# A third bias-table buffer, one bias product on TensorE in every head, and moved shift transposes

### Which function is being tuned?

```python
def _L0_attn_ref(x, w_qkv, b_qkv, w_out, b_out, w1_rpe, b1_rpe, w2_rpe, b2_rpe):
    ...
    scores = jnp.einsum('bhtd,bhsd->bhts', q, k) / np.sqrt(D_HEAD)
    scores = scores + _rpe_bias(T, w1_rpe, b1_rpe, w2_rpe, b2_rpe)[None]
    attn = jax.nn.softmax(scores, axis=-1)
    out = jnp.einsum('bhts,bhsd->bhtd', attn, v)
    ...
x = x + _L0_attn_ref(_layernorm(x, axis=-1), ...)
x = x + _L0_ffn_ref(_layernorm(x, axis=-1), ...)
```

### What was edited?

The tables get a third buffer. The odd heads' pattern `MDMMDMDM` becomes `MDMPDMDM`, as in the even heads, so heads 1 to 14 all have one P step, and the bias of that step is read from the table itself, not from a short load of its own (`load_chunk_bias` goes, with its buffers). A table is now loaded three heads ahead, when the maxima, the `etab` and the P step of the head that held the buffer are done, ahead of the weights and behind the head's operands in the queue. The shift's transposes leave the exp banks for free columns in the values' banks, so the exp's scores alternate over both banks; the first product with the values of a head waits until the next head's shift is copied out. ScalarE makes the second half of the next head's `etab` ahead of the exp of a head's fourth step, not behind it.

```diff
-ETABS = 3
+TABS, ETABS = 3, 3
-BIAS_BY = ("MDMPDMDM", "MDMMDMDM")
+BIAS_BY = ("MDMPDMDM", "MDMPDMDM")
...
 def turn_of(g):
-    return g + 1 + min(HEADS - 1, (g - SHIFT_AT - 1) // KC + 1)
+    return g + 1
...
-        tables = sb("tables", [P, 2 + ETABS, TABW])
-        tab, etab = [tables[:, i, :] for i in range(2)], [tables[:, 2 + i, :] for i in range(ETABS)]
+        tables = sb("tables", [P, TABS + ETABS, TABW])
+        tab, etab = [tables[:, i, :] for i in range(TABS)], [tables[:, TABS + i, :] for i in range(ETABS)]
...
-        shift_ps = [ps[SHIFT_AT_ROW:KROWS, 4 + i, 0:QUERIES // 2].bitcast(BF16) for i in range(2)]
+        shift_ps = [ps[SHIFT_AT_ROW:KROWS, 4, 0:QUERIES // 2].bitcast(BF16)] + [
+            ps[SHIFT_AT_ROW:KROWS, 6 + (h - 1) % 2, 2 * P:2 * P + QUERIES // 2].bitcast(BF16) for h in range(1, HEADS)]
...
                 for h in range(HEADS):
-                    if 1 <= h < HEADS - 2:
-
-                        sp.wait_ge(max_done, (h + 1) * QT)
-                        sp.wait_ge(etab_made, 2 * (h + 1))
-                        load_tab(sp, h + 2)
                     if h + 3 < HEADS:
...
                         load_head(sp, h + 3)
-                    if h + 1 < HEADS and has_chunk_bias(h + 1):
-
-                        if h + 3 >= HEADS:
-                            sp.wait_ge(exp_scores, h * KC)
-                        load_chunk_bias(sp, h + 1)
+                        sp.wait_ge(max_done, (h + 1) * QT)
+                        sp.wait_ge(etab_made, 2 * (h + 1))
+                        if "P" in pattern(h):
+                            sp.wait_ge(exp_scores, h * KC + P_AT + 1)
+                        load_tab(sp, h + 3)
                     if h in WEIGHTS_LOADED:
                         load_weights(sp, *WEIGHTS_LOADED[h])
...
                 for part in range(2):
                     make_etab(0, part)
-                act.wait_ge(max_done, QT)
-                act.wait_ge(etab_made, 2)
                 load_tab(act, 2)
...
                 for g in range(STEPS + OT_COPY_AT + 1):
                     u, k = g // KC, g % KC
+                    if k == EXP_AT[1] and u + 1 < HEADS:
+                        make_etab(u + 1, 1)
                     if g < STEPS:
                         act.wait_ge(exp_scores, g + 1)
...
                         make_etab(u + 2, 0)
-                    if k == EXP_AT[1] and u + 1 < HEADS:
-                        make_etab(u + 1, 1)
...
                 users = {turn_of(g): (exp_done, g + 1) for g in range(STEPS)}
-                users.update({shift_turn(h): (shift_copied, h + 1) for h in range(HEADS)})
+                users[0] = (shift_copied, 1)
...
                     if by(g) == "P":
-                        n = chunk_bias_before(u)
-                        pe.wait_ge(chunk_loaded[n % 2], (n // 2 + 1) * 16)
-                        last = nc.tensor.matmul(exp_ps[turn_of(g) % 2], ident[:, :], chunk_bias[n % 2][:, :],
-                                                start=False, stop=True)
+                        pe.wait_ge(tab_loaded[u % TABS], (u // TABS + 1) * 16)
+                        last = nc.tensor.matmul(exp_ps[turn_of(g) % 2], ident[:, :],
+                                                tab[u % TABS][:, k * P:k * P + QUERIES], start=False, stop=True)
...
                     if k == 0 and u >= 2:
                         pe.wait_ge(norm_done, u - 1)
+                    if k == 0 and u + 1 < HEADS:
+                        pe.wait_ge(shift_copied, u + 2)
...
                 def transpose_shift(h):
-                    wait_bank(shift_turn(h))
+                    if h == 1:
+                        pe.wait_ge(v_ready, 2)
+                    if h >= 3:
+                        pe.wait_ge(norm_done, h - 2)
                     pe.wait_ge(shifts_ready, h + 1)
```

More of the change, by code:

```diff
@@ L81, in done_before @@
     return sum(by(i) == kind for i in range(g))
[L84 to L91, removed]
 def max_steps_at(g):
@@ L115, in adds_at @@
     return [] if m < FIRST_ADD else list(range(due + 1)) if m == FIRST_ADD else [due]
-def shift_turn(h):
-    return 0 if h == 0 else turn_of((h - 1) * KC + SHIFT_AT) + 1
 def build(nc, x_keys, x_queries, rpe_pack, w_pack, row_pack, w_last, w_gate, w_up, w_down, out):
@@ L184, in build @@
         rden = [sb(f"rden{i}", [P, QT]) for i in range(2)]
-        chunk_bias = rest[1:3]
         tail_rden = sb("tail_rden", [P, 2, 2])
@@ L252, in build @@
         qk_loaded = [sem(f"qk_loaded{i}") for i in range(4)]
-        tab_loaded = [sem(f"tab_loaded{i}") for i in range(2)]
-        chunk_loaded = [sem(f"chunk_loaded{i}") for i in range(2)]
+        tab_loaded = [sem(f"tab_loaded{i}") for i in range(TABS)]
         max_scores, max_done = sem("max_scores"), sem("max_done")
@@ L310, in load_tab @@
             row = bias_rows[h, 0:TABW]
[L311 to L318, removed]
+            sp.dma_start(tab[h % TABS][:, :], bass.AP(row.tensor, row.offset, [[1, P], [1, TABW]]))\
+              .then_inc(tab_loaded[h % TABS], 16)
         def load_weights(sp, i, part):
@@ L530, in make_etab @@
                     if part == 0:
-                        act.wait_ge(tab_loaded[h % 2], (h // 2 + 1) * 16)
+                        act.wait_ge(tab_loaded[h % TABS], (h // TABS + 1) * 16)
                         if h >= ETABS:
@@ L535, in make_etab @@
                     cols = slice(part * EXP_COLS, (part + 1) * EXP_COLS)
-                    nc.scalar.activation(etab[h % ETABS][:, cols], tab[h % 2][:, cols], ACT.Exp).then_inc(etab_made, 1)
+                    nc.scalar.activation(etab[h % ETABS][:, cols], tab[h % TABS][:, cols], ACT.Exp).then_inc(etab_made, 1)
                 def copy_shift(h):
                     act.wait_ge(shift_in_ps, h + 1)
-                    nc.scalar.copy(qst[h % 4][SHIFT_AT_ROW:KROWS, :], shift_ps[shift_turn(h) % 2]).then_inc(shift_copied, 1)
+                    nc.scalar.copy(qst[h % 4][SHIFT_AT_ROW:KROWS, :], shift_ps[h]).then_inc(shift_copied, 1)
                 def copy_ot(h):
@@ L689, in take_max @@
                     if q == 0:
-                        dve.wait_ge(tab_loaded[u % 2], (u // 2 + 1) * 16)
+                        dve.wait_ge(tab_loaded[u % TABS], (u // TABS + 1) * 16)
                         if u >= 2:
@@ L694, in take_max @@
                     nc.vector.tensor_tensor_reduce(
-                        out=max_ps[a % 2], in0=max_ps[a % 2], in1=tab[u % 2][:, q * P:q * P + SEQ], scale=1.0,
+                        out=max_ps[a % 2], in0=max_ps[a % 2], in1=tab[u % TABS][:, q * P:q * P + SEQ], scale=1.0,
                         scalar=-3.0e38, op0=ALU.add, op1=ALU.max, accum_out=row_max[u % 2][:, q:q + 1])\
@@ L971, in transpose_shift @@
                 def transpose_shift(h):
-                    wait_bank(shift_turn(h))
+                    if h == 1:
+                        pe.wait_ge(v_ready, 2)
+                    if h >= 3:
+                        pe.wait_ge(norm_done, h - 2)
                     pe.wait_ge(shifts_ready, h + 1)
                     for q in range(QT):
-                        last = nc.tensor.transpose(shift_ps[shift_turn(h) % 2][:, q * P:(q + 1) * P], shifts[:, q, :], identb[:, :])
+                        last = nc.tensor.transpose(shift_ps[h][:, q * P:(q + 1) * P], shifts[:, q, :], identb[:, :])
                     last.then_inc(shift_in_ps, 1)
```

### Where does the old version spend its time?

How to read it: one execution, slowest core, us unless ns; L and a number is a source line. 1 busy time by engine, 2 the same in 40 slices (tenths; PEclk the granted TensorE clock), 3 DMA queues, 4 the chain that set the end, 5 groups by cost and what they waited for, 6 DMA issues and landing times.

```text
span 206.1 us, 4968 instructions; the slowest of 8 cores (201.1 to 206.1 us)
## 1 busy us (share of the span) xinstructions
PE 186.2 (90%) x1802; PEld 114.5 (56%) x1802; DVE 175.6 (85%) x373; ACT 129.9 (63%) x239; POOL 134.6 (65%) x154
## 2 busy tenths in 40 slices
PE   5777989998999968999999999999789999999993
PEld 5554546444544433544444434445358888888883
DVE  6986799999996949499799999999996668787885
ACT  2136478996996972798898998998874123223220
POOL 8654009999999896299899999999805281800000
PEclk9999999999999995799999999999999999999999
DMA  4406936386699997429836443510000000000001
GB/s 127 148 19 149 331 70 180 138 231 155 140 213 191 201 236 222 172 52 255 235 92 196 168 113 146 186 35 0 3 0 3 0 3 0 0 0 2 3 0 51
DMA packets 8258, 23.00 MB, mean 112 GB/s; under 512 B 1066, under 2 KB 2650, under 8 KB 8234
## 3 DMA queue, kind: packets, MB, share of 16 engines
q1 hardware_dynamic: 7946, 21.74, 37.8%
q10 hardware_dynamic: 288, 0.95, 1.8%
HBM read 21.29 MB, written 1.39 MB: 110 GB/s over the span
## 4 chain that ended last, share of the span: by engine, by line
PE 47%; ACT 13%; DMA 11%; DVE 10%; issue 10%; POOL 6%; ACTq 0%; SPq 0%; DVEq 0%; POOLq 0%
DMA tables<-bias_rows 8%; ACT prob L566 8%; PE ps L967 7%; PE ps L947 7%; PE ps L1092 6%; POOL prob L442 5%; DVE ps L694 4%; PE ps L929 4%; PE ps L1079 4%; PE ps L1081 3%; PE ps L1080 3%; DMA xq<-x_queries 3%; PE ps L886 3%; DVE prob L720 2%; ACT tables L536 2%
## 5 line engine op out<-in xcount | busy, mean ns | idle before, releaser
L442 POOL TENSOR_TENSOR prob<-prob,tables 128x512 f32<-128x512 f32 x68 | 99.5, 1491 | 10.4 <-ACT prob L566 10.1
L694 DVE CUSTOM_DVE_ANT_0 ps<-ps,tables 128x1024 f32<-128x1024 f32 x64 | 77.5, 1234 | 12.1 <-DMA tables<-bias_rows 6.3
L566 ACT ACTIVATE prob<-ps 128x512 f32<-128x512 f32 x128 | 73.0, 599 | 15.6 <-PE ps L952 9.1
L947 PE MATMUL ps<-qst,kst 98*128 98x512 bf16 x128 | 49.0, 389 | 4.7 <-ACT prob L566 2.1
L720 DVE TENSOR_TENSOR prob<-prob,tables 128x512 f32<-128x512 f32 x53 | 43.9, 838 | 0.0
L929 PE MATMUL ps<-kst,qst 72*128 72x512 bf16 x128 | 38.9, 387 | 2.6 <-DVE row_max L694 2.6
L967 PE MATMUL ps<-prob,vall 128*32 128x128 f32 x1024 | 35.6, 280 | 0.1
L967 PEld LDWEIGHTS ps<-prob,vall 128*32 128x32 f32 x1024 | 26.5, 111 | 12.7 <-issue 6.5
L947 PEld LDWEIGHTS ps<-qst,kst 98*128 98x128 bf16 x128 | 12.2, 97 | 33.5 <-ACT prob L566 20.8
L536 ACT ACTIVATE tables<-tables 128x704 f32<-128x704 f32 x32 | 25.0, 783 | 1.4 <-DMA tables<-bias_rows 0.8
L590 ACT ACTIVATE prob<-ps 128x512 f32<-128x512 f32 x16 | 9.6, 598 | 25.7 <-PE ps L1081 24.0
(11 more groups left out here) (135 smaller groups left out, 195.5 us busy)
## 6 DMA issues: line engine op xcount, KB each, us to landing
tables<-bias_rows SPq DMA_DIRECT2D x15, 704.0 KB, 6.3
kst<-k_planes SPq DMA_DIRECT2D x14, 144.0 KB
rest<-bias_rows SPq DMA_DIRECT2D x7, 256.0 KB, 5.0
w_raw<-w_gate SPq DMA_DIRECT2D x2, 512.0 KB, 8.6
w_raw<-w_up SPq DMA_DIRECT2D x2, 512.0 KB, 8.4
w_raw<-w_down SPq DMA_DIRECT2D x2, 512.0 KB, 8.5
qst<-q_planes SPq DMA_DIRECT2D x42, 24.0 KB
tables<-bias_rows ACTq DMA_DIRECT2D x1, 704.0 KB, 6.0
```

The source lines that it names most:

```text
L442: pool.tensor_tensor(prob[g % PROBS][:, :], prob[g % PROBS][:, :], etab[u % ETABS][:, k * P:k * P + QUERIES], ALU.mult).then_inc(pool_mult ...
L566: nc.scalar.activation(prob[g % PROBS][:, :], exp_ps[turn_of(g) % 2], ACT.Exp).then_inc(exp_done, 1)
L694: nc.vector.tensor_tensor_reduce(out=max_ps[a % 2], in0=max_ps[a % 2], in1=tab[u % 2][:, q * P:q * P + SEQ], scale=1.0, scalar=-3.0e38, op ...
L947: last = nc.tensor.matmul(exp_ps[turn_of(g) % 2], kst[u % 4][0:KROWS, k * P:(k + 1) * P], qst[u % 4][0:KROWS, :], start=True, stop=by(g) ! ...
```

### How fast was the old version?

| | before |
|---|---|
| median of 3 runs | 204.66 us (204.18 to 206.64) |
| the profiled execution | 207.86 us; span of its slowest core 206.1 us |
| spans of the 8 cores in it | 201.1 to 206.1 us |
| busy share of the span | PE 90%, DVE 85%, POOL 65%, ACT 63% |
| chain that ended last | PE 47%, ACT 13%, DMA 11%, DVE 10%, issue 10%, POOL 6% |
| table loads (704 KB) | 6.3 us from issue to landing (median) |

### What happened to the run time?

New time over old: 1.0228, so slower.

| | before | after |
|---|---|---|
| median | 205.49 us (204.18 to 206.64, 4 runs) | 210.43 us (210.06 to 211.27, 4 runs) |
| ratio of after to before | | 1.0228, 95% interval 1.0182 to 1.0273 |
| spans of the 8 cores in the profiled execution | 201.1 to 206.1 us | 203.8 to 208.3 us |

The kernel became slower by 2.3%, where 198.7 us and a gain were forecast.

The account below looks back on a forecast made before the run. The prediction took GpSimd to set the pace of the loop over heads, with VectorE next. Gains of 3.5 us in the loop and 2.5 us from the tables took 204.66 us to 198.7 us, range 195.2 to 203.2 us.

Parts of the forecast that it names:

- GpSimd's pace: Loop over heads: GpSimd sets the pace; one multiplication fewer gives 14.5 to 14.6 us a pair, 3.5 us over seven pairs.
- TensorE's product: Odd heads: TensorE gains 0.88 us of bias product, 0.47 us of issue behind it; half of ScalarE's table runs meanwhile.
- VectorE's sum: Loop over heads: VectorE comes next after GpSimd; its 14.4 us of work leave at most 0.6 us a pair.
- the strongest rival: Follow-up theory: the first product with the values waits for the copied shift, about 0.4 us in each of 15 heads.
- The tables: Table loads: earlier release takes out most of the spread between cores, about 2.5 us of the median.
- The other side: Table loads landing late: VectorE waits some 0.5 us in most heads, about 209 us; chance of slower by over 2% 0.05.
- The sum: Whole kernel: 3.5 us from the loop and 2.5 us from the tables, together 6 us, giving 198.7 us.

### Why was the prediction wrong?

**The main cause.** The bias product that the odd heads gained went to TensorE, which had no room for it, and lies on the path that paces the changed loop. That path runs by turns through TensorE and ScalarE (TensorE may be two exp banks ahead of ScalarE and no more), and TensorE is the fuller of the two: it was busy for 14.28 of 15.08 us in a pair of heads before the change and is busy for 15.30 of 15.83 us after it. The product put its 0.86 us there in every odd head, which went from 7.01 to 7.92 us, while the even heads, which had a product already, went only from 8.07 to 7.92 us. A pair of heads grew from 15.08 to 15.83 us. With only this product added to the kernel before, the time rose by 2.5% (ratio 1.0247, 1.0175 to 1.0320), which is all that the change loses (1.0228); with it alone taken out of the change, the ratio is 1.0053 (0.9997 to 1.0108). How much of the 0.53 us that TensorE still idles in a pair comes from its turns with ScalarE was not separated by any run.

**GpSimd's pace: the first step that failed.** The forecast read "busy for 14.8 of 15.1 us" as the engine that sets the pace, and expected 14.5 to 14.6 us a pair from relieving it. The reading of the kernel before has support in its trace: the chain through that pair, on core 1, holds GpSimd for some 7 of 15.08 us, TensorE for 0.4 us and the bias product not at all. Its first head (start, us, what; POOL is GpSimd, ACT ScalarE, PE L975 the transposition of a shift on TensorE):

```profile
103.31 1.23 POOL prob L442
104.55 0.58 ACT prob L566
105.12 0.61 ACT tables L536
...
106.86 0.61 ACT prob L566
...
107.92 3.04 POOL prob L442 x2
...
111.53 0.40 PE ps L975 x4
```

The relief came too: GpSimd's busy time fell to 13.63 us. But it was worth less than the 3.5 us put down for it, and next to nothing in the later heads: with the odd heads' product left out, so that GpSimd has eight multiplications a pair and TensorE nothing more, the pair takes 15.05 us; with nine, in the change with the odd heads' pattern put back, 15.00 us. An earlier pair takes 14.69 against 14.86 us, and the whole kernel differs by 1%, about 2 us (ratios 0.9948 and 1.0053). The chain of the pair with eight multiplications still holds GpSimd for 5.2 of 15.05 us, although GpSimd is busy for only 13.10 of them: the multiplications wait for ScalarE's exp, the split of the next head's maxima waits behind them in GpSimd's order, and the shift's transposition waits for the split. The end of that chain:

```profile
115.05 1.26 POOL prob L415
116.31 0.61 POOL shifts L404
117.33 0.40 PE ps L950 x4
```

So a shorter list of multiplications did not take GpSimd off the path; no run moved the split, which would test this.

The busy shares misled because part of them is waiting. VectorE has the same instructions in a pair before and after, yet its busy time grew from 14.50 to 15.45 us with the pair. The pair before, core 1 (PE, PEld, DVE, ACT and POOL busy):

```profile
103.46:118.54 15.08, 14.28 (x172) 6.80 (x172) 14.50 (x27) 13.73 (x27) 14.81 (x14) 1.00 0.57 165
```

The instructions of VectorE and GpSimd, core 6 after, 90 to 141 us (count, then ns minimum, median, maximum):

```profile
L691 DVE TENSOR_TENSOR prob<-prob,tables x19: 684/687/1615, 91.0 to 138.5; 128x512 f32<-128x512 f32 x19
L665 DVE CUSTOM_DVE_ANT_0 ps<-ps,tables x27: 1222/1233/1267, 89.8 to 140.4; 128x1024 f32<-128x1024 f32 x27
L415 POOL TENSOR_TENSOR prob<-prob,tables x27: 1270/1772/1807, 89.3 to 140.3; 128x512 f32<-128x512 f32 x27
```

VectorE's product and GpSimd's, both of two operands in SBUF, stretch from 0.69 to 1.6 us and from 1.27 to 1.8 us; VectorE's maxima, with one operand in PSUM, keep to 1.22 to 1.27 us. The Trainium skill, page "SBUF — State Buffer", section "Who interferes with whom", says that a VectorE instruction with two SBUF inputs contends with a GpSimd instruction that reads SBUF, and that the port pair they share is an exclusive lock; these rows agree. The Trainium skill, page "Perfetto Trace Analysis", section "Identifying the Most-Contended Engine", would have the engine of the highest occupancy improved first, and takes occupancy as a fair measure of how close GpSimd is to its roofline; here GpSimd had the highest (14.81 of 15.08 us), and with one of its nine multiplications taken away the pair took 15.05 us and with all nine 15.00 us, so the measurement decides.

**TensorE's product: the step that turned the sign.** The forecast had the right price, 0.88 us and some issue behind it, and put it down as covered, by half of ScalarE's table running meanwhile and by the transposes' turn of the exp banks. TensorE's own sum was left out: 14.3 us of work and 0.88 us more are 15.2 us a pair, above the 14.5 to 14.6 us forecast and above the 15.1 us of before. Nothing on ScalarE can hide that. Measured, 0.78 us of the 0.88 us show in the pair (15.83 us with the product, 15.05 us with it left out), and the chain after holds the product in full, with the half table on ScalarE now running beside it, off the chain. ScalarE had waited up to 0.96 us for the product; it now waits 0.29 us for it and 0.74 us for the scores behind it, 1.03 us in all. That half table and the third buffer together are worth nothing there: a pair took 15.87 us in the kernel before with the product added, and 15.88 us in the change with the shift's transposes in the exp banks as before. VectorE's sum, which was to leave 0.6 us a pair, was off as well: eight maxima of 1.234 us and six products of 0.838 us are 14.9 us and not 14.4, which leaves 0.2 us.

**The shift's transposes.** The forecast gave their move no price of its own, and rightly: putting them back moved the pair from 15.83 to 15.88 us and the ratio from 1.0228 to 1.0227 (1.0123 to 1.0332). The new wait that comes with them, the first product with the values for the copied shift, was the strongest rival, and fell with that.

**The tables: right in the loop, not in the time.** VectorE's waits for tables, 6.3 us on the slowest core before, are gone after, as forecast. But the 2.5 us that this was to bring did not come: the forecast put the spread of the cores down to the tables, and they lie 4.5 us apart (203.8 to 208.3 us; 4.2 to 5.6 us over the four runs) where they lay 5.0 us apart. The four slowest cores now wait 1.8 to 2.3 us for another load, the third head's keys, as on core 1 of the change (PE's wait, us in total, times, longest):

```profile
PE ps L900 <- DMA kst<-k_planes: 2.3, 1, 2.3
```

One core of the kernel before has this wait too, 2.1 us. Issuing the third table's load later again, as before the change, did not take it away: one core had 3.6 us of it, others 2.3 to 2.8 us for the table, and the time stayed (210.82 us). In the trace of the change the spread is there early: at the transposition of the second head's shift the slowest core, core 5, is 4.3 us behind core 6 (39.62 against 35.32 us), and it is still 4.4 us behind at 140.79 us. Of this, 2.8 us were there at the transposition before, ahead of the wait for the keys. On core 1 the granted clock of TensorE, after 2.33 us of that wait and about 1 us of work, was 0.50 (the 1.2 GHz level) from 36.2 to 39.3 us. So the spread comes from the start, in part from loads; what decides which core is hit stays open.

**The other side.** The way to a slower kernel that the forecast named, at 209 us, was tables landing late at a faster pace. The time was near and the mechanism was not this one: no core of the change waits for a table. The product on TensorE was named in that sentence only as an addition.

**The sum.** Core 1 before and core 6 after, both with few waits, reach the same transposition of a shift at 81.07 and 81.01 us, and a later one, seven heads on, at 133.60 and 136.41 us; their spans are 201.1 and 203.8 us. So seven of the loop's later heads take 2.9 us more after the change, and at their ends these two cores differ by 2.7 us, where the medians differ by 4.9 us. In the earlier heads the change's longer pairs (15.28 for 14.82 us) and the table waits that it saves cancel. The remaining 2.2 us lie between the least delayed core and the slowest one; the profiled execution of before, 207.86 us, was slower than every run in its median, so the two traces cannot settle them, and they stay open.

### What carries over to other kernels?

Before an engine is given work, add that work to its own busy time in one iteration. Here 14.3 us and 0.88 us on TensorE were more than the whole pair was to take, and that could be read before any run. Where four engines are busy for nine tenths of the pace or more, the next limit stands right behind the first: the chain of the pair ran through GpSimd and ScalarE before, through TensorE and ScalarE after.

A high busy share is no measure of what relief will bring, least of all on two engines that read the same memory, where a part of it is waiting. It helps to compare iterations of one trace that differ in the work to be moved: before the change, the head with the bias product on TensorE took 8.07 us and the one without it 7.01 us. That was a warning and no proof, for the chain of the longer head ran through GpSimd and not through the product.

### What did the runs show of the hardware?

Where products of VectorE and GpSimd, both with two SBUF operands, overlap in time, one of the two is stretched, to 2.4 and 1.4 times its shortest time (0.69 to 1.6 us, 1.27 to 1.8 us). On core 6 of the change VectorE's product begun at 105.07 us took 0.69 us and GpSimd's, begun at 105.09 us, 1.81 us; VectorE's product begun at 110.05 us, inside four multiplications of GpSimd in a row, took 1.61 us. All of it counts as busy: GpSimd's busy time fell by 1.18 us for one multiplication taken away (14.81 to 13.63 us a pair), and VectorE's rose by 0.95 us with no instruction added.
